# A four-layer diffusion transformer: the order of work in 8-wide self-attention and at the start is changed

### What is the reference?

```python
def _attn(q, k, v):                      # 16 heads, HD = 8
    q, k, v = (a.reshape(a.shape[0], a.shape[1], H, HD).transpose(0, 2, 1, 3) for a in (q, k, v))
    scores = jnp.einsum('bhnd,bhmd->bhnm', q, k) * HD ** (-0.5)
    p = jax.nn.softmax(scores, axis=-1)
    o = jnp.einsum('bhnm,bhmd->bhnd', p, v)
    return o.transpose(0, 2, 1, 3).reshape(o.shape[0], o.shape[2], D)
h = _ln(x, ln1_w, ln1_b) * (1 + sc1[:, None, :]) + sh1[:, None, :]
q, k, v = jnp.split(h @ Wqkv + bqkv, 3, axis=-1)
x = x + _attn(q, k, v) @ Wos + bos
```

### Which lines change?

Four edits. The fold moves from before block 0 into block 0, behind its projections, on all three engines. The load of the output biases is issued after the loads of x, the context and layer 0's weights, with a semaphore of its own that GpSimd waits for in block 0. In the 8-wide self-attention VectorE does `with_maxima(0)` after two of the four reductions of `maxima(1, 0)`, and TensorE does `scores_by_keys(0, 1)` ahead of `maxima_turned(1)`. ORDER of all five engines and BANKS are new throughout.

```diff
 ORDER = dict(
-    tensor=("0001110000000000001000111111001000101111110000100101011101110101010101100100100110000010111100010101"
+    tensor=("0010000100001010000000111110100101001111101000101001001011101100010010101010110001011101101001010101"
...
 BANKS = (
-    "0123456732546624731031704132561074327014756052305213746521025416031742761403502135240762571362146043"
+    "0012345315067567241027314523701467301452356350742163705412614372065732142540210673210351246076470312"
...
+        bias_loaded = sem("bias_loaded")
...
                 sp.dma_start(consts[:, :], t["consts"]).then_inc(consts_loaded, 16)
-                sp.dma_start(out_bias[:, :, :].rearrange("p k d -> p (k d)"),
-                             t["out_bias"].partition_broadcast(P)).then_inc(consts_loaded, 16)
                 for s in range(STREAMS):
                     load(sp, s, 0)
                 sp.dma_start(weights[0][:, :], t["weights0"]).then_inc(weights_loaded[0], 16)
+                sp.dma_start(out_bias[:, :, :].rearrange("p k d -> p (k d)"),
+                             t["out_bias"].partition_broadcast(P)).then_inc(bias_loaded, 16)
                 sp.dma_start(weights[2][:, 0:FCOLS[1]], t["fold"]).then_inc(fold_loaded, 16)
                 for la in (1, 3):
                     sp.dma_start(weights[la][:, :], t[f"weights{la}"]).then_inc(weights_loaded[la], 16)
-                sp.wait_ge(consts_loaded, 32)
+                sp.wait_ge(consts_loaded, 16)
                 sp.wait_ge(mods_loaded, 32)
...
             @block.gpsimd
             def _(pool):
-                pool.wait_ge(consts_loaded, 32)
+                pool.wait_ge(consts_loaded, 16)
...
-            for part in range(3):
-                yield
...
+            def fold_weights():
+
+                for part in range(3):
+                    yield
...
                     if kind == "self" and not rope:
                         yield from project_values(0)
                         yield from project_values(1)
+                    if k == 0:
+                        yield from fold_weights()
...
                     yield from scores_by_keys(0, 0)
                     yield from scores(1, 1)
+                    yield from scores_by_keys(0, 1)
                     yield from maxima_turned(1)
-                    yield from scores_by_keys(0, 1)
                     yield from values(0)
...
-                    def maxima(x, ti):
-
-                        for g in range(4):
+                    def maxima(x, ti, gs=range(4)):
+
+                        for g in gs:
...
                         yield from maxima(0, 1)
-                        yield from maxima(1, 0)
+                        yield from maxima(1, 0, range(0, 2))
                         yield from with_maxima(0)
+                        yield from maxima(1, 0, range(2, 4))
                         yield from maxima(1, 1)
                         yield from with_maxima(1)
...
+                if k == 0:
+                    eng.wait_ge(bias_loaded, 16)
                 g_.tensor_tensor(b.xb[:, :, :], b.xs[turn % 2][:, :, :],
                                  out_bias[:, j, :].unsqueeze(1).broadcast_to([P, NT, D]), ALU.add)\
```

More of the change, by code:

```diff
@@ L75 @@
 ORDER = dict(
-    tensor=("0001110000000000001000111111001000101111110000100101011101110101010101100100100110000010111100010101"
[L77 to L107, removed]
-            "11101000011111"),
@@ L109 @@
[L109 to L132, removed]
+    tensor=("0010000100001010000000111110100101001111101000101001001011101100010010101010110001011101101001010101"
+            "0101011011111011101000000010000011001111110100011001111100111110001001010110010100001010101010111110"
+            "1010001000110010101011000001101001100000000101011000101111101011010101110010110100010010101010010111"
+            "1011101010101110100101010101011111111101101001000000011010001011111000101101100101111011010011010011"
+            "1001000011001111011001010100011010011001111010000010000001000111010101101100111000100110011000111011"
+            "0001000110100110100111100110100011010101010110111110111010000000100000110011111101000110101111010111"
+            "1000010101101001010000101010101011111010100010001100101010110001001100101000000001010110001111110001"
+            "1101010101011011100000101010101001011110111010101011100010111001011011111111011010010000000111000001"
+            "1111100010110110011011101110001110001101010000101011110110010101000110101100101110100001010100000000"
+            "1111110010101010110000011000011101101011000010011001110001011101101000110101010101101111101110100000"
+            "0010001001001111110100101001111100111110000101010101010000101010101010111110101000100011001010101100"
+            "0010101100100000000100111001111011001101001101101010111000001010101010010111101110100110111001001100"
+            "1100111111111101101001000000011010000111111000101101100110111011010011010011100100001010111101100101"
+            "0100011010101010111100001000100000000111111010011010001110000101010101110011000100011010101010011011"
+            "0110110001010101010110111101111010000000100000110011111110000110011111001111100001010110100101000010"
+            "1010101011111010100010001100101010110001010100011000000001010101101100110111101001011010010101001010"
+            "1001110001110111011010101011101000111001010111111111011010010000000110100100111110001011011001101110"
+            "1110001110001110010000101011110110010101000110101100101111"),
@@ new lines @@
+    scalar=("0010000010000000111000000111011111100001110000111100001101010001011001010111111011111100010001001111"
+            "0101100001100111111100000000000000110001101011100101111111110100101010000001111101111110000000000100"
+            "0000011011000111110000111100001010001110011111111011101111010101111100001010111000001010111111000000"
+            "0011111101100000000111011101110101110000011011101000011111000001000010001100101000111110000111000010"
+            "1110001101010001011000110111110111111010100001001111010110000110011111110000000000000100001110011101"
+            "0101111111110100101010000001111101111110000000000100000000111100011111000011110000101000111011101111"
+            "1011110111000111111100000011111000001010111111000000001111111100000000101011110111010111000001101110"
+            "1000011111011000000000101000111000011110000111000011101010101100000101100101011111011111101010001001"
+            "1100110110000110101111110000000000000000011110011011001111111111010010101000000111110111111000000000"
+            "0100000001100110011111000101110000110000110011111111011110111100101111110000101011100000101011111100"
+            "0000001111110100100000011101110111010111000001101110100001111100010000000101100101010001111000011100"
+            "0011110010011100001001100101011111011111100011001000111011101000011001111111000000000000010100011001"
+            "1011001111111111010010101000000111110111111000000000100000000111101000111100001111000010100011011110"
+            "1111101110111100110111110000010111100000101011111100000000111111110000000010111101011101011100000110"
+            "11101000011111"),
@@ new lines @@
+    vector=("0011011000000000101001000001101101011001010100110101100011001010101001111101111101000011000010000111"
+            "1111000110000010111100001100001011111000000001011101111001000011111101100001011111111110111000000000"
+            "0000111111110100001011110000000100111100100000000000000110010011100011101011110101111101111100001110"
+            "1010011010100101000101111111011110011111000100100000110011111111001111000001100111010000011100001011"
+            "1110000010101010010000001101111111111110010010111111000000010011111010000111111100000011111010000111"
+            "1010000010000000111001010101011001001101011000100111000110011111011011100100110000100000111111100101"
+            "0000101111000001100001111110000000010111011110010000111111101000001111111111110110000000000000111111"
+            "1101000001111100000010001111001000000000000010101000111000110101111100111111011111000110100110011001"
+            "1001010001011111110111100111110000101000001100111111110011110000011001110100000111000010111110000010"
+            "0110100100000110101111111111110100010111110000000100111110100001111111000000111111000001111011000001"
+            "0100000100010101010110011001101100100001110010100111110111001010011010001001000111111001010000101111"
+            "0000110000101111100000000110110111100100001111011100000111111111110111001000000000001111111011000001"
+            "1111000000100011110010000000000000101000101110001110101111110111100111110010010110010110101001001001"
+            "0111111110111001110110001001000101101011111101101100000110011101000001110000101111100000101100100100"
+            "0001010111111111111100001101111100000001001111101000101111110000001111110000110111000000101110000000"
```

(102 more changed lines are left out.)

### What does the profiler show before the change?

One profiled execution on the slowest core, in us unless ns is written; L12 is line 12 of the kernel. 1 busy time (PEld: TensorE's weight loads), 2 busy tenths in 40 slices (PEclk: granted clock), 3 DMA queues, 4 the chain that ended last, 5 costly groups with the idle time before them and its releaser, 6 DMA issues.

```text
span 1815.5 us, 32429 instructions
## 1 busy us (share of the span) xinstructions
PE 1541.1 (85%) x11588; PEld 1060.8 (58%) x11588; DVE 1256.6 (69%) x3151; ACT 922.4 (51%) x2735; POOL 316.7 (17%) x454
## 2 busy tenths in 40 slices
PE   6997889888898778977899877997789987899777
PEld 5676366664667446655466745666447773567635
DVE  2877579775487747877448765887745776597764
ACT  2754456344575245643557535474356644465444
POOL 1001032310101114131010111503111010241301
PEclk9999899898999989998999999998899998999789
DMA  8000011100000002010000000201000000010000
GB/s 337 1 10 1 1 53 42 59 1 1 4 1 6 1 1 80 22 60 1 1 4 1 13 1 1 94 7 54 1 1 7 1 1 1 25 70 30 30 1 7
DMA packets 23980, 46.89 MB, mean 26 GB/s; under 512 B 4625, under 2 KB 9489, under 8 KB 23057
## 3 DMA queue, kind: packets, MB, share of 16 engines
q1 hardware_dynamic: 23824, 44.83, 6.6%
HBM read 16.50 MB, written 1.05 MB: 10 GB/s over the span
## 4 chain that ended last, share of the span: by engine, by line
PE 60%; DVE 21%; ACT 9%; issue 5%; DMA 2%; POOL 2%; SPq 0%; DVEq 0%; ACTq 0%; POOLq 0%
PE psum L449 51%; PE psum L452 9%; ACT keys_probs L898 5%; DVE qT L1238 5%; DVE keys_probs L1308 2%; ACT hT L898 1%; DVE negmax L1287 1%; ACT qT L898 1%; DVE x_normed L1151 1%; DMA weights<-in_fold 1%; DVE qT L1263 1%; DVE negmax L1327 1%; DVE x L1382 1%; POOL rstd L1399 1%; DVE keys_probs L1344 1%
## 5 line engine op out<-in xcount | busy, mean ns | idle before, releaser
L898 ACT ACTIVATE keys_probs<-psum,negmax 128x256 f32<-128x256 f32 (+1 forms) x768 | 312.7, 429 | 64.8 <-DVE negmax L1287 36.8
L449 PE MATMUL psum<-hT,weights 128*128 128x256 f32 x1152 | 293.2, 400 | 36.7 <-ACT hT L898 35.1
L449 PEld LDWEIGHTS psum<-hT,weights 128*128 128x128 f32 x1152 | 216.0, 197 | 89.7 <-ACT hT L898 50.2
L1397 POOL TENSOR_SCALAR var_eps<-mean_var 128x2 f32<-128x2 f32 x96 | 21.6, 225 | 1268.2 <-DVE mean_var L1112 1267.7
L898 ACT ACTIVATE keys_probs<-psum 128x512 f32<-128x512 f32 x320 | 167.2, 613 | 136.5 <-PE psum L449 136.2
L452 PE MATMUL psum<-consts,keys_probs 128*128 128x128 f32 x1280 | 186.8, 281 | 16.6 <-DVE keys_probs L1308 10.8
L898 ACT ACTIVATE qT<-psum 128x256 f32<-128x256 f32 (+1 forms) x224 | 100.5, 451 | 188.4 <-PE psum L449 170.0
L449 PE MATMUL psum<-keys_probs,qT 64*64 64x64 f32 (+1 forms) x2048 | 167.8, 336 | 31.6 <-POOL qT L1413 24.0
L1238 DVE TENSOR_REDUCE qT<-psum 128x2 f32<-128x512 f32 x256 | 159.9, 682 | 43.4 <-PE psum L449 43.3
L449 PE MATMUL psum<-weights,qT 128*128 128x128 f32 x1152 | 163.2, 285 | 28.7 <-ACT qT L898 22.5
L452 PEld LDWEIGHTS psum<-consts,keys_probs 128*128 128x128 f32 x1280 | 144.5, 144 | 69.6 <-issue 33.3
(11 more groups left out here) (119 smaller groups left out, 2239.3 us busy)
## 6 DMA issues: line engine op xcount, KB each, us to landing
values<-probsT SPq DMA_DIRECT2D x64, 128.0 KB, 2.0
values<-keys_probs SPq DMA_DIRECT2D x64, 128.0 KB, 2.1
keys_probs<-probsT SPq DMA_DIRECT2D x64, 128.0 KB, 2.0
weights<-in_weights SPq DMA_DIRECT2D x1, 3584.0 KB, 11.2
weights<-in_weights SPq DMA_DIRECT2D x1, 2816.0 KB, 12.9
weights<-in_fold SPq DMA_DIRECT2D x1, 2688.0 KB, 18.9
keys_probs<-keys_probs SPq DMA_DIRECT2D x16, 128.0 KB, 2.1
keys_probs<-in_mod_w SPq DMA_DIRECT2D x1, 1408.0 KB, 6.2
```

The source lines that it names most:

```text
L449: return nc.tensor.matmul(out, lhsT, rhs, start=start, stop=stop)
L898: return nc.scalar.activation(out, in_, func, **kw)
L1397: g_.tensor_scalar(b.ve[:, :], b.mv[:, :, 1], EPS[la], None, ALU.add).then_inc(*b.pool.mark(k, "ve"))
```

### How long did it take before?

| what | value |
|---|---|
| time, median of 3 | 1819.79 us (1813.22 to 1820.05) |
| the profiled execution | 1817.4 us, span 1815.5 us |
| mean granted clock of TensorE | 0.954 |
| busy TensorE (PE) | 1541.1 us (85%), 11588 matmuls |
| busy VectorE (DVE) | 1256.6 us (69%) |
| busy ScalarE (ACT) | 922.4 us (51%) |
| busy GpSimd (POOL) | 316.7 us (17%) |
| chain that ended last | PE 60%, DVE 21%, ACT 9%, issue 5%, DMA 2%, POOL 2% |

### Did it help?

New time over old: 0.9866, so faster.

| | before | after |
|---|---|---|
| median of 5 | 1819.79 us (1813.22 to 1820.08) | 1797.15 us (1782.01 to 1800.01) |
| ratio, 95% interval | | 0.9866 [0.9834, 0.9899] |
| profiled execution, span | 1817.4, 1815.5 us | 1782.01, 1779.8 us |
| mean granted clock of TensorE in it | 0.954 | 0.970 |
| TensorE busy, profiled | 1541.1 us | 1510.9 us |

The profiled execution after is the fastest of its five. The other four had spans of 1789.8 to 1797.8 us at clocks of 0.955 to 0.960. The kernel before, in eleven further executions, had clocks of 0.949 to 0.958. So the gain of 22.6 us between the medians is had at nearly the same clock, and the profiled execution adds some 15 us of good clock to it. The clock has two levels, 1.2 and 2.4 GHz, so the time at half clock is 2 x (1 - clock) x span: 167 us before, 107 us in this execution after, about 162 us in those at 0.955.

A forecast was written before the change was run, and what follows sets the result against it. TensorE was taken to bound most of the kernel, busy 1541.1 of 1815.5 us. The sum was 1819.8 - 3.5 (start) - 8 (8-wide self-attention) = 1808 us, within 1788 to 1823.

The forecast's parts named there:

- The start: Before block 0: fold behind its projections, first projection near 24 us, 10.6 us earlier; fold's 7.1 us return later; net 3.5 us.
- The 8-wide self-attention, 8 us: 16 times: maxima added two reductions sooner release products by keys and exponentials 1.36 us earlier; about a third counted, 0.5 us each.
- The new order and banks touch every block; I give them nothing either way: All blocks: the new order of steps and new banks were counted as neither gain nor loss.
- The rival to slower, 1830 us: TensorE waits 0.3 us more in each of 48 pairs of blocks (14 us), attention's 8 us lost; slower: chance 0.12.
- The clock: 8-wide self-attention, 180 to 190 us: granted clock of 0.61 in the second half; no gain of its own in the sum.

### Why the prediction of the time held and one of its steps did not

The prediction was 1808 us, faster, within 1788 to 1823; measured were 1797.15 us, ratio 0.9866 [0.9834, 0.9899].

**The main cause.** Most of the gain of 22.6 us comes from the new order and banks, together with the earlier addition of the maxima that they are made for. To the kernel with both edits they are worth 61 us: with the old order and banks it took 1858.5 us, with the new ones 1797.2. And without VectorE's half of the edit they gave no gain: with that half undone and the rest as changed the kernel took 1823.4 us, against 1819.4 us of the kernel before on the same chip. By place, the largest part of the gain lies in layer 2, which neither edit touches. In four turns it takes 545 to 552 us in the four traces of kernels with the whole new order (the changed one, with the fold put back, with VectorE's half undone, with one result's banks changed), and 562 to 564 us in the three with the old order. Clock alone isn't it: in two of the four the clock is low there for 68 us, as it is before, and they take 550.8 and 552.1 us against 563.6. Layers 1 and 3 together, where the 8-wide attention is, take 686.6 us in the changed kernel's fastest execution and 692.2 with the fold put back, against 698.0 before.

What couples edit and order are the banks of PSUM: the kernel has eight, TensorE takes its work in order, and a product that takes a bank which VectorE still has to read stops all that stands behind it. With a single result of the changed kernel in other banks (the moved products by keys in those of the last maxima) it took 1846.5 us, and TensorE's waits of products on the maxima went from 29.7 to 54.3 us. With the edit in the old order and banks the moved products waited for the last maxima, then ran ahead of the turn of the maxima, and VectorE's waits for that turn went from 14.3 to 44.9 us. The Trainium skill says in "TensorE: Matmul & The Clock Gate", section "Step-by-step: what each phase is for", that matmuls stay in program order and only weight loads are pulled ahead. The trace with VectorE's half undone agrees: a projection stood 2.20 us for its bank, until 172.53 us, and the scores behind it, whose last operand was made by 171.50 us, ran at 173.17.

**The start: right, as far as it shows.** The prediction let the first projection begin near 24 us and the fold's 7.1 us come back later, for a net 3.5 us. It began at 23.73 us in place of 34.58, and block 0 ended 4.4 us earlier. With the old order the start gave 3.4 us between two medians (1861.9 and 1858.5) whose intervals overlap. With the fold and the bias load put back in the changed kernel it took 1807.3 us, 10 us more. That isn't the start's worth: block 0 ends there at 126.2 us, 8.1 us later than in the kernel before, in an order made for a fold behind the projections.

**The 8-wide self-attention, 8 us: the mechanism right, the size off.** I counted 1.36 us of earlier release, a third of it, 16 times. Undone in the changed kernel, VectorE's half of the edit alone was worth 26 us. TensorE then waited 40.1 us in 14 waits on the end of `with_maxima` (2.9 us each, against 2.0 us in one wait). Some 22 us of them are waits of the products by keys, which the term counted, at more than the 0.5 us each that I gave. The rest is what the term left out: the bank of the turned maxima, for which the other stream's projection of values (8.8 us) and scores (9.6 us) waited. It also left out that the edit needs other banks and another order: with the old ones it costs 44 us alone (1861.9 us, against 1817.9 before on the same chip).

**"The new order and banks touch every block; I give them nothing either way": the step that failed.** To the edited kernel they were worth 61 us (1858.5 to 1797.2 us), and layer 2, which the sum left as it was, became at least 11 us shorter. The forecast of 1808 us came within 11 us only because this error and the loss that both edits bring with the old order and banks are of opposite sign: 40 lost, 61 won. That the two nearly cancel is luck; nothing in the sum weighed them.

**The rival to slower, 1830 us**, said that a fixed order could make TensorE wait more and give back the gain. It didn't happen in the kernel as changed, but its mechanism is real: with the old order it happened, at 1858 us. In the changed kernel a part of it may show in layer 3, which takes 342.4 us in four turns in place of 337.6 (345.5 with the fold put back).

**The clock.** The prediction read a clock of 0.61 in the attention and put no gain on it. In the profiled execution there was one: 0.970, 15 to 18 us less than at 0.955 (1779.8 against 1794.9 to 1797.8 us). Between the medians the clock is nearly the same. The granted clock falls to its lower level (1.2 of 2.4 GHz) in and behind the 8-wide attention, where TensorE idles: in the same 20 us of it the mean was 0.83 before, 0.91 after. With the edit in the old order TensorE was busy 2.64 of the 5 us from 185 us on, and the clock of the next 5 us was 0.50. The Trainium skill, "TensorE: Matmul & The Clock Gate", section "What's actually happening", says that activity releases the throttle; the longer waits with the edit in the old order (clock 0.939, against 0.954 before) agree.

**What stays open.** Which part of the 61 us is the banks' and which the order's: one result in worse banks cost the changed kernel 49 us, but all 64 of its products then took a bank of the last maxima, and only 36 with the old banks, so this isn't the old banks' share; the old order with new banks wasn't tried. Nor was the new order with neither half of the maxima edit, so it isn't shown what that order is worth without the edit. With the new order and banks in layer 2 alone the kernel took 1835.2 us and layer 2 itself 562.9, no less than before: its gain is had only with the new order around it, and why isn't shown. With them in layers 1 and 3 alone, and the edit, it took 1860.2 us. Both lost at the seams and tell nothing of a layer's share.

### What carries over to other kernels?

In a kernel with a fixed order of issue and few result buffers, a step that is made independent gains nothing until its buffer is independent too: list who read each buffer last, for every step that an edit moves. Price "new order, new buffers" together with the edit, as one term that can be larger than the edit's own, and test an edit within the new order by undoing it there, since alone in the old one it can show the wrong sign. Compare executions at like clocks before a trace is read for a cause.

### What did the runs show that was not expected?

- Small waits add up: with the maxima edit in the old order and banks no wait of TensorE on the maxima was over 3.3 us, but there were 44 in place of 34 (63.8 in place of 30.0 us), the mean granted clock fell from 0.954 to 0.939, and the kernel took 44 us more (1861.9 us). Of the 49.7 us between the two traces TensorE is idle for 33 and busy for 16, with the same matmuls.
- TensorE's busy time is no fixed sum: 1510.9, 1541.1, 1551.8 and 1554.0 us for the same 11588 matmuls (after, before, VectorE's edit undone, both edits in the old order), at clocks of 0.970, 0.954, 0.938 and 0.942.
- Executions of one kernel on one core differ by 20 us, in step with the clock; with VectorE's half of the edit undone: 1812.28 us at 0.954 and 1832.73 us at 0.938.
